# Expert layers of a hybrid transformer block: the down products of a quad of tiles issued in one step

## What was changed

The list of TensorE in the slot phase is the only thing that differs. Before, each step u from 9 on has the down product of tile u - 9. Now the step u = 9 + 4q has those of all four tiles of quad q, tiles 4q to 4q + 3 (three in the last quad), and the three steps behind it have none. The lists of the other engines, the semaphores and the buffers are as they were.

```diff
@@ moe_stage, tensor
                 if u in turn_at:
                     turn_hidden(turn_at[u])
-                if 0 <= u - 9 < SLOT_TILES:
-                    project(u - 9)
+                first = QUAD * ((u - 9) // QUAD)
+                if first >= 0 and (u - 9) % QUAD == 0:
+                    for j in range(first, min(first + QUAD, SLOT_TILES)):
+                        project(j)
```

## What the kernel has to compute

```python
def _L0_ffn_ref(hid, gate_w, u, g, d):      # 16 experts, the best 2 of each token, 56 inner values
    x = hid.reshape(-1, H)
    probs = jax.nn.softmax(x @ gate_w.T, axis=-1)
    vals, idx = jax.lax.top_k(probs, TOP_K)
    vals = vals / jnp.sum(vals, axis=-1, keepdims=True)
    w = jnp.zeros((bs, NUM_EXPERTS)).at[rows, idx].set(vals)
    gate_out = (x @ g.T).reshape(bs, NUM_EXPERTS, INTER)
    up_out = (x @ u.T).reshape(bs, NUM_EXPERTS, INTER)
    h = jax.nn.silu(gate_out) * up_out
    d_r = d.reshape(H, NUM_EXPERTS, INTER)
    out = jnp.einsum('bei,hei,be->bh', h, d_r, w)
...
x = x + _L0_ffn_ref(_layernorm(x), ...)     # once after each attention layer
```

## Baseline

| | us |
|---|---|
| median of 3 runs | 1341.6 (1339.97 to 1346.16) |
| time of the profiled execution | 1343.96 |
| its span | 1342.0 |
| PE busy (TensorE products) | 1170.7, 87% |
| PEld busy (TensorE weight loads) | 938.6, 70% |
| DVE busy (VectorE) | 764.6, 57% |
| ACT busy (ScalarE) | 470.3, 35% |
| POOL busy (GpSimd) | 383.0, 29% |

### Its profile

One profiled execution on the slowest core, in us unless ns is written; L12 is line 12 of the kernel. 1 busy time (PEld: TensorE's weight loads), 2 busy tenths in 40 slices (PEclk: granted clock), 3 DMA queues, 4 the chain that ended last, 5 costly groups with the idle time before them and its releaser, 6 DMA issues. The chain is left out here.

```text
span 1342.0 us, 19570 instructions
## 1 busy us (share of the span) xinstructions
PE 1170.7 (87%) x6410; PEld 938.6 (70%) x6410; DVE 764.6 (57%) x1407; ACT 470.3 (35%) x1212; POOL 383.0 (29%) x338
## 2 busy tenths in 40 slices
PE   6998999999989699869899999999999997379910
PEld 5887777777753589548788888888888884279900
DVE  6302656565856244468586566665666667545444
ACT  3201887787852344233321211212112102154300
POOL 3001353443510545153021212212132100155245
PEclk9999999999999789879999999999999999779965
DMA  7000021111146576453121112111121006167567
GB/s 285 0 0 32 5 75 39 39 39 39 41 139 226 177 234 214 155 169 104 39 74 45 48 32 63 48 47 47 31 63 48 9 1 233 62 210 239 178 196 250
DMA packets 57370, 133.48 MB, mean 99 GB/s; under 512 B 9927, under 2 KB 10055, under 8 KB 56144
## 3 DMA queue, kind: packets, MB, share of 16 engines
q1 hardware_dynamic: 44656, 98.93, 21.9%
q0 software_dynamic: 12640, 33.58, 8.9%
HBM read 101.01 MB, written 39.32 MB: 105 GB/s over the span
## 5 line engine op out<-in xcount | busy, mean ns | idle before, releaser
L1711 DVE SCALAR_TENSOR_TENSOR x_sb<-psum,h_small,x_sb 128x512 f32<-128x512 f32 x256 | 191.7, 749 | 15.3
L930 POOL DMA_INDIRECT f_xg<-xn,f_idx x94 | 97.9, 1041 | 187.9 <-DVE f_idx L1091 107.0
L1261 PE MATMUL psum<-f_gu,f_xT 128*128 x752 | 108.8, 291 | 0.6 <-issue 0.3
L547 POOL TENSOR_TENSOR a_prob<-a_prob,a_rsum 128x512 f32<-128x512 f32 x64 | 66.7, 1042 | 139.4 <-DVE a_rsum L477 139.3
L64 PE MATMUL psum<-h_q_hi,b_xT_hi 128*128 128x512 f32 x256 | 101.5, 396 | 1.6 <-DVE h_q_lo L81 1.6
L1261 PEld LDWEIGHTS psum<-f_gu,f_xT 128*128 128x128 f32 x752 | 99.0, 205 | 5.4 <-issue 3.9
L66 PE MATMUL psum<-h_q_hi,b_xT_lo 128*128 128x512 f32 x256 | 100.0, 391 | 0.0
L65 PE MATMUL psum<-h_q_lo,b_xT_hi 128*128 128x512 f32 x256 | 99.8, 390 | 0.0
L411 ACT ACTIVATE a_prob<-a_prob,a_shift 128x128 f32<-128x128 f32 x256 | 99.4, 397 | 0.7
L987 ACT ACTIVATE f_xT<-psum 128x512 f32<-128x512 f32 x94 | 56.0, 595 | 90.3 <-PE psum L1246 90.3
L1698 DVE TENSOR_TENSOR spare<-psum,spare 128x512 f32<-128x512 f32 x64 | 44.3, 692 | 72.4 <-PE psum L66 72.4
(11 more groups left out here) (231 smaller groups left out, 2862.4 us busy)
## 6 DMA issues: line engine op xcount, KB each, us to landing
y<-f_yo SPq DMA_DIRECT2D x94, 256.0 KB, 2.5
f_raw<-in_wB SPq DMA_DIRECT2D x80, 256.0 KB, 2.7
f_raw<-in_wpT SPq DMA_DIRECT2D x8, 1024.0 KB, 5.2
f_yo<-in_down SPq DMA_DIRECT2D x16, 512.0 KB, 4.9
f_gu<-in_gate_up SPq DMA_DIRECT2D x8, 896.0 KB, 8.9
xn<-f_xg SPq DMA_DIRECT2D x24, 256.0 KB, 8.2
out<-x_sb SPq DMA_DIRECT2D x8, 512.0 KB, 4.5
x_sb<-in_x SPq DMA_DIRECT2D x3, 1024.0 KB, 12.6
```

The lines of the kernel that those rows point to most:

```text
L547: pool.tensor_tensor(p, p, rsum[:, u % 2, :].unsqueeze(2).broadcast_to([P, HPS, P]), ALU.mult).then_inc(s["normed"], 1)
L930: pool.indirect_dma_start(out=xg[:, j % RING, :], out_offset=None, in_=xn_d, in_offset=bass.IndirectOffsetOnAxis(ap=idx[:, j:j + 1].bitcas ...
L1261: ins = pe.matmul(gu_ps[q % 2][:, j % QUAD, :], xTs[:, j % XT, k * P:(k + 1) * P], gu[:, ds(expert[j], 1), k * PAIR:(k + 1) * PAIR].squeez ...
L1711: dve.scalar_tensor_tensor(xt, psum[:, 4 + r, :], prob[:, t % 2, r:r + 1], xt, ALU.mult, ALU.add).then_inc(s["o_added"], 1)
```

## Forecast, written ahead of the run

TensorE, full in the slot phase, was taken as the bound: 5.08 + 3.90 = 8.98 us per quad against 7.68, 1.3 more, taken as 1.2; 22 x 1.2 = 26 us gave 1367 us, range 1355 to 1379.

## On the chip

The edit cost 2.9% of the run time.

The changed kernel takes 1383.08 us (median of 4 runs, 1379.18 to 1386.41) against 1343.55 us for the kernel before beside it (4 runs, 1339.97 to 1346.16). The ratio is 1.0286, 95% interval 1.0259 to 1.0313: about 39.5 us slower, in the direction that was forecast, but beyond the forecast range.

A forecast was written before the change was run, and what follows sets the result against it.

The forecast's parts named there:

- TensorE bounds the slot phase: Mid slot phase of an expert layer: TensorE busy 20.00 of 20.00 us, so any new wait there adds to the time.
- The chain through VectorE: Per quad, hidden transposes to fourth down product: hT_lo ends after 1.96 us, then 1.28 + 0.61 + 0.69 = 2.58 us.
- the rest of the quad stays as it was: Fourth down product's end to next hidden transposes: 7.68 - 4 x 0.54 = 5.52, less 1.62, so 3.90 us.
- down products in a row run closer: Consecutive down products on TensorE may run a little closer, so 1.2 us per quad was taken instead of 1.3.
- The sum: Over both layers' slot phases, 22 of 24 quads at 1.2 us each: 26 us, all reaching the kernel's end.
- The strongest way to the other side: Slot phase: copies keep up, four down products save some 0.3 us in 24 quads: about 1334 us; chance of faster 0.04.

## Afterwards

### Why the forecast had the direction right and the size too small

**The main cause of the measured 39.5 us.** TensorE issues four down products in one step, but there are three PSUM banks for them, and VectorE frees these in an order made for one product per step. TensorE, which had been full (20.00 of 20.00 us, now 18.64), waits in every quad. With the loads of the expert numbers left out of both kernels, so that nothing else differs, the change costs 1369.64 - 1343.44 = 26.2 us: 25.9 us in the two slot phases. Of these, VectorE's order is shown by a run: with all four copies of a quad put ahead of the next low part of the hidden values (hT_lo), and TensorE's list that of the changed kernel, the time fell from 1383.08 to 1369.29 us, by 14 us. The other 12 us or so are put down to the waits on hT_lo and on the one new copy by the trace, not by a run of their own. The rest of the loss, 12.6 us in the phases, is a second cost: TensorE's own load of the next tile's expert number, which a down product per step had covered. Left out of the kernel before, these loads gave back 1.9 us of slot phase; left out of the changed kernel, 14.5 us, and the whole kernel fell from 1383.08 to 1369.64 us.

**That TensorE bounds the slot phase, and a new wait adds to the time: right.** The two phases grew by 38.5 us, the kernel by 39.5 us. Nothing behind them absorbed it.

**The chain through VectorE: right, to 0.01 us.** The forecast added hT_lo, two old copies, the silu-times-up product and one new copy: the fourth down product 1.96 + 2.58 = 4.54 us after the start of the hidden transposes. The trace of the changed kernel has 4.53 us (528.63 to 533.16), and 4.43 us with the loads left out. With the copies put ahead of hT_lo the fourth down product started 1.86 us after hT_lo in place of 2.58. The Trainium skill, page "PSUM — Partial Sum Buffer", section "Engine vs sequencer instructions", says that ScalarE, VectorE and GpSimd work through their queues strictly first in, first out; by that rule the trace agrees: the silu was over at 530.94 (530.58 + 0.36), but the product that needs it started at 531.70, behind the two old copies.

**That the rest of the quad stays as it was: this step failed.** The forecast took 3.90 us from the end of the fourth down product to the next hidden transposes, being what was left of the old 7.68 us without four products of 0.54 us. That hides an assumption, that a step without a down product costs only what it did with one, less 0.54 us. Measured from the start of the fourth product it was 5.16 us in early quads and 4.76 us in late ones, where the forecast's 3.90 and 0.54 make 4.44: 0.72 and 0.32 us more. The excess is the load of the expert number. In the quads of the first layer read here it takes 0.3 to 0.57 us itself and its register work another 0.15 us, and the gate and up products, which need the number, start only behind it; from the slot transposes to these it was 0.64 us in an early quad, where the kernel before had 0.44. With the loads left out, the way was 4.50 us. The Trainium skill, page "Advanced Engine Details and Errata", section "Sequencer Loop", says that an engine's sequencer puts engine instructions into a queue but executes control instructions itself. The trace agrees in that the load stands among the rows of TensorE's own queue, not of its array, at a median of 406 ns early and 304 ns late.

**That down products in a row run closer: wrong.** For this the forecast cut its own computed 1.3 us per quad to 1.2. In the changed kernel they started 0.70, 0.60 and 1.13 us apart, where a down product had taken 0.54; packing saved nothing as long as the banks were not free. With the copies moved ahead the first three ran 0.56 and 0.46 us apart, together 0.06 us less than twice 0.54.

**The sum: its 26 us came out without the loads (26.2 us), but in part by luck.** It charged 22 quads 1.2 us each. In the middle of a phase a quad without the loads takes 8.92 us from one hidden copy to the next, as against 7.61: 1.31 us more, the computed 1.3 and not the 1.2 taken. But, as far as one profile of each shows, only 20 quads paid it. The first quad of each layer, which finds the banks empty, cost nothing (17.6 us for the two first quads together in either kernel, though single ones differ by a microsecond), as the forecast said. The last one, which it did charge, has three tiles and no fourth down product, and from the last hidden copy to the end of the kernel it is 60.9 us in the changed kernel and 61.4 us in the other (both without the loads). The term that was missing, 12.6 us for the loads, is the whole of the error: 25.9 + 12.6 = 38.5. The measured 1383.08 us lies 4 us above the upper end of the range, 1379.

**The strongest way to the other side did not come.** It had VectorE's copies keep up, so that TensorE never waits, and 1334 us. The new waits of the down products on VectorE disprove it; these are the changed kernel's waits, who for whom, total us, times, longest:

```profile
PE psum L1286 <- DVE f_yo L1145: 11.8, 22, 2.0
...
PE psum L1286 <- DVE f_hT_lo L81: 6.3, 20, 1.5
...
PEld psum L1286 <- issue: 46.5, 85, 2.4
```

They come 22 times for a copy, the number of full quads in both layers, and 20 times for hT_lo, where the kernel before had 2 and 3. The third row puts 46.5 us ahead of the down products' weight loads down to "issue" (9.0 us before): time spent waiting for VectorE appears under that name too, as ahead of the fourth down product, where 0.83 us of it stand beside a wait for f_yo.

### What to carry to other kernels

When work is regrouped in an engine's list, follow the buffers' release in the other engine's list too: four products into three banks wait for whatever that engine has queued ahead of the copy, here 1.28 + 0.61 us, and then for the copy itself, 0.69 us. And ask of every piece that is moved away what it was covering: a step that loses its long products also loses the cover of its register loads, and "old step less the products" was then too low, here by 0.3 to 0.7 us per quad. Moving such a load elsewhere in the same queue is no gain by itself: put among the down products it gained nothing (1383.17 us).

### What the runs showed of the hardware that was not expected

- The load of one number into a register of TensorE took 295 to 672 ns in the changed kernel, and its length went by its place in the list. In early quads of the first layer the loads of the first two steps behind the four down products took 508 to 574 ns, those of the next two 297 to 303 ns; in late quads the first took 305 to 308 ns and the second 311 to 453 ns. The changed kernel's quads were accordingly 9.68 us early (519.58 to 529.26 by their hT_hi copies) and about 9.3 us late.
- With the fourth down product put one step later, the load right behind the other three took 460 to 1062 ns in the middle of the first layer's phase; with the loads put among the down products, the one ahead of the fourth took 609 to 901 ns; and with VectorE's copies moved ahead as well, all loads there took 296 to 313 ns. No run shows what slows a load, and it stays open. The DMA engines' share in the changed kernel was 0.65 from 520 to 530 us and 0.31 from 550 to 560 us, which fits its early and late quads but shows nothing.
- With the loads gone the quads became even. In the kernel before, those between the first and the last two of a layer took 7.67 to 8.03 us each, and 7.61 or 7.62 without the loads, though its time hardly moved (1343.44 us).
- Idle time of TensorE's weight loads under "issue" stood beside a wait on another engine's semaphore in one place (ahead of the fourth down product) and was the queue's own load in another: ahead of the gate and up products it fell from 8.1 to 0.7 us with the loads left out. The profile gives both the same name.
